# A two-layer graph kernel: the values' cast, products and low halves of a head moved into that head's own turn on ScalarE and VectorE

## The chip, the cores and the metric

One core of one Trainium2 chip runs the whole kernel. The metric is the device time of one execution in microseconds (us). TensorE is written PE, VectorE DVE, ScalarE ACT, GpSimd POOL and SyncE SP, as the profile writes them.

## The reference

Two layers on N = 2048 nodes with D = 512 features, each with a normalisation and a residual:

```
h = relu(layernorm(x));  x = x + elu(attention(h) @ W_out + b_out)
h = relu(layernorm(x));  x = x + quantised_graph_layer(h, adj)

attention: seq = (h @ W_seq) in 16 heads of 32
  scores[h,i,j] = leaky_relu(s1[h,i] + s2[h,j], 0.2), masked by adj[i,j]
  hidden[i,h,:] = sum_j softmax_j(scores) * seq[j,h,:]
```

Only the attention's loop over the 16 heads is touched by the change.

## The kernel before, in words

The exponential of a leaky score is one of two products of a term of i and a term of j, and which of the two it is depends on the sign of s1 + s2. So for each head the kernel makes a 0/1 mask of 2048 x 2048 (is s1 + s2 positive, and is there an edge), and PE multiplies it, and the adjacency itself, by a small matrix of values. These values are 16 tiles of 128 x 132, stored as a high and a low half in 16 bits.

**The mask buffers.** `masks` has two slots, head h using slot h % 2, and each head is worked in four groups g of four key tiles. Of the 16 tiles ACT makes 12 in an even head and 11 in an odd one (`ACT_OF`, line 69), by a sigmoid of 128 x 2048 (line 499), and DVE makes the other 4 or 5 (line 724). In group 3 DVE makes one tile in an even head and two in an odd one. When a group's tiles are there, DVE cuts them with the adjacency (`adjacency`, line 732), and that frees PE for the group (`masks_ready`). PE frees a group of a slot for the head after next by `mask_free`.

**The values.** `value_products(h)` (DVE, line 768) writes the products into `vtmp`, `value_high(h)` (ACT, line 471) casts them to the high halves, and `value_low(h)` (DVE, line 774) subtracts and writes the low halves. `vparts` and `vtmp` have two buffers each, by h % 2. PE waits in group 0 of head h for `staged` to reach h + 1, which `value_low(h)` raises.

**PE.** In each group it goes through eight PSUM banks, two query tiles in each, four keys, and two matmuls for each (lines 948 and 952). So a head is 4 groups x 8 banks x 8 = 256 pairs of matmuls. In group 0 it waits at each bank for `evac_done`: DVE must have reduced that bank of the head before (`evacuate`, line 741). In group 3 it reports each bank as it fills (`bank_full`), and the last by `mask_free`. PE's loop over heads is a hardware loop with four heads in its body (`BODY`, line 64).

**The order on DVE** is written out by hand. In head h, for each g: own mask tiles, in g >= 2 two evacuations of head h - 1, the cut with the adjacency, in g >= 2 two more evacuations; in g = 0 then the products, and in g = 3 the low halves. So in group 2 banks 0 and 1 stand before the cut and 2 and 3 behind it, and in group 3 banks 4 and 5 before it and 6 and 7 behind it. After g = 3 comes `combine(h - 1)` (lines 754 to 761), and then the odd jobs of some heads (`wout_low` in head 4, line 710, among them).

**The order on ACT** is, for each g, a wait for the group to be free and its sigmoids; the cast stands behind the sigmoids of g = 2 and is that of head h + 1. From head 2's values on, it first waits until PE has finished the last head that read the same buffer:

```
if h >= 2:
    act.wait_ge(mask_free, (h - 1) * UG)
act.activation(values[:, h % 2, :, 0], vtmp[:, h % 2], ACT.Copy).then_inc(high_ready, 1)
```

**SP** loads a row of s1 for each head (`row_load`, line 281), when the cuts of the head before last are done. Between rows 4 and 5 it waits for `wout_low` (`wo_ready`) and loads a weight into the buffer that this has read.

Of the kernel before, what the change touches and what calls it, by code (L numbers as in the profile page):

```python
# [34 lines left out]
def gat_block_kernel(nc, x, adj, w_seq, a1, a2, w_out, b_out, adj_sf, w_l1, wgt_alpha, act_alpha, act_alpha2, out):  # L35
# [19 lines left out]
    H = D // DH  # L55
# [6 lines left out]
    UG = NT // JG  # L62
# [9 lines left out]
    def act_tiles(h, g):  # L72
        return range(g * JG, g * JG + ACT_OF[h % 2][g])
# [10 lines left out]
    with ExitStack() as ctx:  # L84
# [102 lines left out]
        def sems(names):  # L187
            return [ctx.enter_context(nc.semaphore(n)) for n in names.split()]
# [17 lines left out]
        staged, region_left, mask_free, act_masks, masks_made, masks_ready = sems(  # L206
            "staged region_left mask_free act_masks masks_made masks_ready")
# [221 lines left out]
        def _(act):  # L429
# [36 lines left out]
            def value_high(h):  # L466

                act.wait_ge(scaled, h + 1)
                if h >= 2:
                    act.wait_ge(mask_free, (h - 1) * UG)  # L470
                act.activation(values[:, h % 2, :, 0], vtmp[:, h % 2], ACT.Copy).then_inc(high_ready, 1)  # L471

            def wout_high():

                act.wait_ge(zback_ready, 1)
                act.activation(wout16[:, :, 0, :], wstage3, ACT.Copy, scale=pc("wo_scale")).then_inc(wo_high, 1)

            def weight_sum():

                act.wait_ge(w1_in, 16)  # L480
                act.activation(wqflat, wstage, ACT.Copy, accum_out=pc("w1_sum")).then_inc(w1_sum_ready, 1)

            def weight_squares():

                act.wait_ge(w1_nmean_ready, 1)
                act.wait_ge(w1_sum_ready, 1)
                act.activation(wqflat, wstage, ACT.Square, bias=pc("w1_nmean"), accum_out=pc("w1_ss")).then_inc(w1_ss_ready, 1)

            value_high(0)
            for h in range(H):  # L490
                act.wait_ge(s1row_in[h % SLOTS], 16 * (h // SLOTS + 1))
                act.wait_ge(negs_ready, 2)
                for g in range(UG):
                    if h >= SLOTS:
                        act.wait_ge(mask_free, (h - SLOTS) * UG + g + 1)
                    elif h or g:
                        act.wait_ge(region_left, 1)
                    for key in act_tiles(h, g):
                        act.activation(masks[:, h % SLOTS, key, :], s1row[:, h % SLOTS, :], ACT.Sigmoid,  # L499
                                       bias=sharps[:, key, h:h + 1], scale=SHARP, saturate=False).then_inc(act_masks, 1)  # L500
                    if g == 2 and h + 1 < H:
                        value_high(h + 1)
                if h == 3:
                    wout_high()
                if h == 6:
                    weight_sum()
                if h == 8:
                    weight_squares()
# [49 lines left out]
        def _(dve):  # L558
# [135 lines left out]
            def wout_peak():  # L694

                dve.wait_ge(wout_in, 16)
                dve.tensor_reduce(pc("wo_part"), wstage3, AX_XY, ALU.max, apply_absolute_value=True).then_inc(wo_part_ready, 1)
# [15 lines left out]
            def layer2_scales():  # L713

                dve.wait_ge(params_ready, 1)
                link(dve.tensor_scalar(fscale[:], empty[:], -1.0, 1.0, ALU.mult, ALU.add))
                dve.tensor_scalar(fscale[:], fscale[:], pc("out_scale"), None, ALU.mult)
                dve.wait_ge(brow_in, 16)
                dve.tensor_scalar(brow[:], brow[:], -1.0, None, ALU.add)

            def own_masks(h, g):

                for key in dve_tiles(h, g):
                    dve.tensor_scalar(masks8[:, h % SLOTS, key, :], s1row[:, h % SLOTS, :], negs[:, key, h:h + 1],  # L724
                                      float(ONE8), ALU.is_ge, ALU.mult).then_inc(masks_made, 1)

            def adjacency(h, g):

                tiles = slice(g * JG, (g + 1) * JG)
                dve.wait_ge(masks_made, dve_count(h, g))  # L730
                dve.wait_ge(act_masks, act_count(h, g))
                dve.tensor_tensor(masksw[:, h % SLOTS, tiles], masksw[:, h % SLOTS, tiles], adjTw[:, tiles],  # L732
                                  ALU.bitwise_and).then_inc(masks_ready, 1)

            def evacuate(h, b):

                if b < NB - 1:
                    dve.wait_ge(bank_full, h * (NB - 1) + b + 1)
                else:
                    dve.wait_ge(mask_free, (h + 1) * UG)  # L740
                dve.tensor_reduce(sums[:, h % 2, QB * b:QB * (b + 1)].rearrange("p q a c -> p (q a) c"),  # L741
                                  bank[b][:, 0:QB * HC].rearrange("p (k l c) -> p k c l", k=QB * 2, l=2),
                                  AX_X, ALU.add).then_inc(evac_done, 1)
# [3 lines left out]
            def combine(h, tiles):  # L747

                combines[0] += 1
                n = combines[0]  # L750
                count = tiles.stop - tiles.start
                part = sums[:, h % 2, tiles]
                dve.wait_ge(evac_done, NB + h * NB + tiles.stop // QB)
                dve.tensor_tensor(part, part, uvals[:, tiles, h, :].unsqueeze(3).to_broadcast([P, count, 2, C]), ALU.mult
                                  ).then_inc(comb_mul, 1)
                dve.wait_ge(comb_mul, n)
                dve.tensor_tensor(comb[:, tiles], part[:, :, 0, :], part[:, :, 1, :], ALU.add).then_inc(comb_add, 1)
                dve.wait_ge(comb_add, n)
                dve.reciprocal(rden[:, tiles], comb[:, tiles, DH]).then_inc(rden_done, 1)
                dve.wait_ge(rden_done, n)  # L760
                dve.tensor_tensor(seqh[:, tiles, h, 0:DH], comb[:, tiles, 0:DH],  # L761
                                  rden[:, tiles].unsqueeze(2).to_broadcast([P, count, DH]), ALU.mult).then_inc(r_free, 1)

            def value_products(h):

                if h >= 2:
                    dve.wait_ge(staged, h - 1)
                dve.tensor_tensor(vtmp[:, h % 2], seqh[:, :, h, :].unsqueeze(1).to_broadcast([P, 2, NT, C]),
                                  expab[:, :, :, h].unsqueeze(3).to_broadcast([P, 2, NT, C]), ALU.mult).then_inc(scaled, 1)

            def value_low(h):

                dve.wait_ge(high_ready, h + 1)
                dve.tensor_tensor(values[:, h % 2, :, 1], vtmp[:, h % 2], values[:, h % 2, :, 0], ALU.subtract
                                  ).then_inc(staged, 1)

            value_products(0)
            for h in range(H):
                dve.wait_ge(s1row_in[h % SLOTS], 16 * (h // SLOTS + 1))
                for g in range(UG):  # L780
                    if h >= SLOTS:
                        dve.wait_ge(mask_free, (h - SLOTS) * UG + g + 1)
                    elif h or g:
                        dve.wait_ge(region_left, 1)
                    own_masks(h, g)
                    if h and g >= 2:
                        for b in (4 * g - 8, 4 * g - 7):
                            evacuate(h - 1, b)
                    if h == 0 and g == 0:
                        value_low(0)  # L790
                    adjacency(h, g)
                    if h and g >= 2:
                        for b in (4 * g - 6, 4 * g - 5):
                            evacuate(h - 1, b)
                    if g == 0 and h + 1 < H:
                        value_products(h + 1)
                    if g == UG - 1 and h + 1 < H:
                        value_low(h + 1)
                if h:
                    combine(h - 1, slice(0, NT))  # L800
                if h == 1:
                    layer2_scales()
                    wout_peak()
                if h == 2:
                    wout_scales()
                if h == 4:
                    wout_low()
                if h == 9:
                    quantise_weights()
# [245 lines left out]
```

## Time and profile before

| | |
|---|---|
| median of 3 runs | 740.61 us |
| all three | 733.99, 740.61, 742.49 us |
| the profiled execution's own time | 734.86 us |
| its span, first to last instruction | 733.0 us |
| granted clock of TensorE, mean over the span | 0.937 |
| busy: PE, DVE, ACT, POOL | 591.2, 542.4, 514.6, 99.1 us |

The rows are of the one profiled execution. 1.00 of granted clock is 2.4 GHz and 0.50 is 1.2 GHz. A busy engine is not the same as a bound: over the loop of the heads (from 124.8 to 592.6 us) PE, DVE and ACT all work most of the time and each of them waits for another. In a timeline row the first number is the start in us, the second the length, and what stands in brackets is the idle time of that engine just before and what ended it. A group of n like instructions is one row with xn.

### The profile page before, as it was taken

The numbers are of one execution on the slowest core, as the hardware profiler recorded it, in microseconds if no ns is written. First come the engines' busy times: TensorE is split into PE (matmuls) and PEld (weight loads), VectorE is DVE, ScalarE is ACT, GpSimd is POOL, SyncE is SP. The second block draws the span as 40 slices with busy tenths as digits, with TensorE's granted clock in tenths as the row PEclk, the third lists the DMA queues.
The fourth block names the chain that finished last, engine by engine and source line by source line (L and its number), as shares of the span: only waits on it lengthen the run. The fifth ranks groups of instructions, "written<-read, shape, count | busy, mean of one in ns | idle before, by whom it ended". The sixth has DMA issues, their size and how long they took to land.

```text
span 733.0 us, 21671 instructions
## 1 busy us (share of the span) xinstructions
PE 591.2 (81%) x9669; PEld 495.2 (68%) x9669; DVE 542.4 (74%) x682; ACT 514.6 (70%) x392; POOL 99.1 (14%) x179
## 2 busy tenths in 40 slices
PE   0579981959798783969879879879869988999998
PEld 0445651959698683969879869779769954444443
DVE  3899966689778628967868988859868458998322
ACT  4578938997969339797978976967978036887200
POOL 2644522000000000000002000000000025553000
PEclk9999995979998995989999999999989999999999
DMA  7467823101100040110110110101100600000121
GB/s 264 161 225 274 282 83 116 59 2 60 59 3 3 4 174 1 60 59 3 60 61 3 60 59 3 59 13 51 60 2 3 232 2 0 3 0 1 72 85 74
DMA packets 14528, 51.18 MB, mean 70 GB/s; under 512 B 2272, under 2 KB 2528, under 8 KB 10336
## 3 DMA queue, kind: packets, MB, share of 16 engines
q1 hardware_dynamic: 14432, 49.72, 18.9%
q8 instruction: 82, 1.34, 0.8%
q14 instruction: 14, 0.11, 0.1%
HBM read 45.39 MB, written 4.33 MB: 68 GB/s over the span
## 4 chain that ended last, share of the span: by engine, by line
PE 49%; DVE 19%; ACT 18%; issue 8%; DMA 3%; POOL 2%; SPq 0%; DVEq 0%; ACTq 0%; POOLq 0%
PE bank L948 24%; ACT region L499 16%; PE bank L952 12%; PE bank L965 7%; DVE region L732 6%; PE bank L920 2%; DMA s1row<-s_rows 2%; DVE sums L741 1%; DVE vparts L855 1%; DVE region L823 1%; DVE lnst L825 1%; DVE region L835 1%; PE bank L1016 1%; DMA region<-in_L_gnn_W_seq 1%; DVE adjT L657 1%
## 5 line engine op out<-in xcount | busy, mean ns | idle before, releaser
L948 PE MATMUL bank<-vparts,region 128*128 128x132 f16 x4096 | 389.1, 227 | 93.4 <-DVE sums L741 66.9
L948 PEld LDWEIGHTS bank<-vparts,region 128*128 128x128 fp8e4 x4096 | 380.7, 100 | 96.1 <-issue 96.0
L952 PE MATMUL bank<-vparts,adjT 128*128 128x66 f16 x4096 | 388.3, 197 | 0.0
L952 PEld LDWEIGHTS bank<-vparts,adjT 128*128 128x128 fp8e4 x4096 | 375.6, 100 | 1.4 <-issue 1.4
L499 ACT ACTIVATE region<-s1row,sharps 128x2048 fp8e4<-128x2048 f32 x184 | 350.2, 1988 | 19.9 <-DMA s1row<-s_rows 19.9
L732 DVE TENSOR_TENSOR region<-region,adjT 128x2048 uint32<-128x2048 uint32 x64 | 146.5, 2290 | 73.0 <-ACT region L499 72.2
L724 DVE TENSOR_SCALAR region<-s1row,negs 128x2048 uint8<-128x2048 f32 x72 | 91.4, 1279 | 11.6 <-DMA s1row<-s_rows 11.6
L741 DVE TENSOR_REDUCE sums<-bank 128x132 f32<-128x264 f32 x128 | 50.0, 424 | 26.7 <-PE bank L952 26.7
L471 ACT ACTIVATE vparts<-vtmp 128x1056 f16<-128x1056 f32 x16 | 18.0, 1124 | 61.3 <-PE bank L952 60.9
L965 PE MATMUL bank<-region,adjT 128*128 128x512 f16 x256 | 56.1, 379 | 0.0
L1016 PE MATMUL bank<-wout,region 128*128 128x512 f16 x192 | 47.4, 400 | 0.0
L413 POOL TENSOR_TENSOR vparts<-seqh,vparts 128x512 f16<-128x512 f32 x16 | 18.2, 1142 | 205.8 <-ACT vparts L516 205.8
L965 PEld LDWEIGHTS bank<-region,adjT 128*128 128x128 fp8e4 x256 | 25.1, 98 | 30.2
L920 PE MATMUL bank<-region,vtmp 128*128 128x512 f16 x192 | 44.3, 380 | 0.0
L860 DVE SCALAR_TENSOR_TENSOR s1row<-bank,fscale,region 128x512 f32<-128x512 f32 x16 | 11.7, 749 | 35.1 <-PE bank L965 35.1
L1016 PEld LDWEIGHTS bank<-wout,region 128*128 128x128 f16 x192 | 19.4, 102 | 24.0 <-issue 4.6
L899 PE MATMUL bank<-identh,region 128*128 128x128 f16 x128 | 10.6, 231 | 29.3 <-POOL region L389 29.2
L447 ACT ACTIVATE region<-region 128x2048 f16<-128x2048 f32 x16 | 30.3, 1896 | 3.8 <-DMA region<-in_adj 3.8
L899 PEld LDWEIGHTS bank<-identh,region 128*128 128x128 f16 x128 | 8.3, 103 | 33.4 <-issue 24.4
L920 PEld LDWEIGHTS bank<-region,vtmp 128*128 128x128 f16 x192 | 17.9, 98 | 19.1 <-issue 0.3
L516 ACT ACTIVATE vparts<-seqh 128x512 f16<-128x512 f32 x16 | 9.8, 621 | 26.2 <-DVE seqh L761 26.2
L542 ACT ACTIVATE region<-bank 128x1024 f16<-128x1024 f16 x16 | 16.4, 1022 | 15.6 <-PE bank L993 15.6
(129 smaller groups left out, 561.0 us busy)
## 6 DMA issues: line engine op xcount, KB each, us to landing
region<-in_adj SPq DMA_DIRECT2D x16, 1024.0 KB, 5.1
s1row<-s_rows SPq DMA_DIRECT2D x16, 1024.0 KB, 4.7
region<-in_x SPq DMA_DIRECT2D x16, 256.0 KB, 3.2
region<-in_x SPq DMA_DIRECT2D x4, 1024.0 KB, 9.8
out_x<-s1row SPq DMA_DIRECT2D x16, 256.0 KB, 2.0
region<-in_L_gnn_W_seq SPq DMA_DIRECT2D x1, 1024.0 KB, 6.8
vparts<-in_L_gnn_W_out SPq DMA_DIRECT2D x1, 1024.0 KB, 8.9
vparts<-in_L_gnn_weight SPq DMA_DIRECT2D x1, 1024.0 KB, 5.4
```

The costliest lines, as they stand in the source:

```text
L413: pool.tensor_tensor(heads_of(hid16[:, t % 2, 1]), seqh[:, t, :, 0:DH], heads_of(hid16[:, t % 2, 0]), ALU.subtract).then_inc(hid_low, 1)
L447: act.activation(adjb[:, b, :], adjf[:, b, :], ACT.Copy, accum_out=deg[:, t:t + 1]).then_inc(adj_cast, 1)
L499: act.activation(masks[:, h % SLOTS, key, :], s1row[:, h % SLOTS, :], ACT.Sigmoid, bias=sharps[:, key, h:h + 1], scale=SHARP, saturate=Fal ...
L724: dve.tensor_scalar(masks8[:, h % SLOTS, key, :], s1row[:, h % SLOTS, :], negs[:, key, h:h + 1], float(ONE8), ALU.is_ge, ALU.mult).then_in ...
L732: dve.tensor_tensor(masksw[:, h % SLOTS, tiles], masksw[:, h % SLOTS, tiles], adjTw[:, tiles], ALU.bitwise_and).then_inc(masks_ready, 1)
L741: dve.tensor_reduce(sums[:, h % 2, QB * b:QB * (b + 1)].rearrange("p q a c -> p (q a) c"), bank[b][:, 0:QB * HC].rearrange("p (k l c) -> p ...
L899: ins = pe.transpose(bank16[u % 2][:, part * KC + c, :], h16[:, u % 2, part, c * P:(c + 1) * P], identh[:])
L920: ins = pe.matmul(bank[2 + u % 2][:], hT[:, u % HB, a, c, :], wseq16[:, c, b, 0:D], start=c == 0 and n == 0, stop=c == KC - 1 and n == 2)
L948: pe.matmul(bank[b][:, q * HC:(q + 1) * HC], masks[:, j % SLOTS, key, tile], vparts[:, j % 2, key, :], start=key == 0 and q == 0, stop=Fal ...
L952: ins = pe.matmul(bank[b][:, q * HC + 2 * C:(q + 1) * HC], adjT8[:, key, tile], vparts[:, j % 2, key, 2 * C:HC], start=False, stop=key == ...
L965: ins = pe.matmul(bank[t % 8][:], adjT8[:, jt, t * P:(t + 1) * P], supq[:, jt, :], start=jt == 0, stop=jt == NT - 1)
L1016: ins = pe.matmul(bank[2 + u % 2][:], hidT[:, u % 2, a, c, :], wout16[:, c, b, :], start=c == 0 and n == 0, stop=c == KC - 1 and n == 2)
```

## The change

All three steps that make the values of head h stood in head h - 1 and now stand in head h. On ACT the cast moves from behind the sigmoids of group 2 to ahead of those of group 3, behind group 3's own wait. Its own wait on `mask_free` is dropped; group 3's wait asks for the same count. On DVE the products follow the cut of group 0 of head h, and the low halves follow the evacuations of group 3 of head h. Head 0's values are made as before. The instructions and their number are the same, and no buffer changes.

```diff
             def value_high(h):
                 act.wait_ge(scaled, h + 1)
-                if h >= 2:
-                    act.wait_ge(mask_free, (h - 1) * UG)
                 act.activation(values[:, h % 2, :, 0], vtmp[:, h % 2], ACT.Copy).then_inc(high_ready, 1)
...
+                    if h and g == UG - 1:
+                        value_high(h)
                     for key in act_tiles(h, g):
                         act.activation(masks[:, h % SLOTS, key, :], s1row[:, h % SLOTS, :], ACT.Sigmoid,
                                        bias=sharps[:, key, h:h + 1], scale=SHARP, saturate=False).then_inc(act_masks, 1)
-                    if g == 2 and h + 1 < H:
-                        value_high(h + 1)
...
-                    if g == 0 and h + 1 < H:
-                        value_products(h + 1)
-                    if g == UG - 1 and h + 1 < H:
-                        value_low(h + 1)
+                    if h and g == 0:
+                        value_products(h)
+                    if h and g == UG - 1:
+                        value_low(h)
```

## Rows read from the trace of the kernel before

**Rows 1.** The table of waits: who waited for whom, us, times, longest.
```profile
DVE region L732 <- ACT region L499: 72.2, 26, 6.0
PE bank L948 <- DVE sums L741: 66.9, 25, 12.6
ACT vparts L471 <- PE bank L952: 60.9, 12, 6.1
...
PE bank L948 <- issue: 11.1, 5, 3.4
```

**Rows 2.** Timeline of PE, head 9: the 129th and 193rd matmul of line 948.
```profile
414.53 0.22 PE L948 MATMUL bank<-vparts,region 128*128 128x132 f16 x1
...
420.19 0.22 PE L948 MATMUL bank<-vparts,region 128*128 128x132 f16 x1
```

**Rows 3.** Timeline of PE, head 11: its first matmul, and its first in bank 6.
```profile
455.74 0.22 PE L948 MATMUL bank<-vparts,region 128*128 128x132 f16 x1
...
463.78 0.27 PE L948 MATMUL bank<-vparts,region 128*128 128x132 f16 x1 [3.64 <-DVE sums L741]
```

**Rows 4.** Timeline of ACT at the same boundary of heads.
```profile
456.00 1.13 ACT L471 ACTIVATE vparts<-vtmp 128x1056 f16<-128x1056 f32 x1 [6.07 <-PE bank L952]
```

**Rows 5.** Timeline of DVE at the same boundary of heads.
```profile
450.99 0.43 DVE L741 TENSOR_REDUCE sums<-bank 128x132 f32<-128x264 f32 x1 [1.52 <-PE bank L952]
...
454.93 2.47 DVE L724 TENSOR_SCALAR region<-s1row,negs 128x2048 uint8<-128x2048 f32 x2
457.32 0.76 DVE L741 TENSOR_REDUCE sums<-bank 128x132 f32<-128x264 f32 x2
461.00 2.29 DVE L732 TENSOR_TENSOR region<-region,adjT 128x2048 uint32<-128x2048 uint32 x1 [2.92 <-ACT region L499]
463.21 0.77 DVE L741 TENSOR_REDUCE sums<-bank 128x132 f32<-128x264 f32 x2
```

**Rows 6.** Timeline of DVE, head 1, groups 2 and 3.
```profile
157.20 2.29 DVE L732 TENSOR_TENSOR region<-region,adjT 128x2048 uint32<-128x2048 uint32 x1 [1.51 <-ACT region L499]
...
162.48 0.76 DVE L741 TENSOR_REDUCE sums<-bank 128x132 f32<-128x264 f32 x2
163.16 2.28 DVE L732 TENSOR_TENSOR region<-region,adjT 128x2048 uint32<-128x2048 uint32 x1
...
166.04 1.25 DVE L774 TENSOR_TENSOR vparts<-vtmp,vparts 128x1056 f16<-128x1056 f32 x1
```

**Rows 7.** Timeline of ACT, head 0: the cast of head 1's values.
```profile
133.28 1.11 ACT L471 ACTIVATE vparts<-vtmp 128x1056 f16<-128x1056 f32 x1
```

**Rows 8.** Timeline of DVE, heads 4 and 5: the late s1 row.
```profile
253.29 1.25 DVE L774 TENSOR_TENSOR vparts<-vtmp,vparts 128x1056 f16<-128x1056 f32 x1
...
257.38 2.35 DVE L710 SCALAR_TENSOR_TENSOR wout<-vparts,par,wout 128x2048 f16<-128x2048 f32 x1
268.76 1.29 DVE L724 TENSOR_SCALAR region<-s1row,negs 128x2048 uint8<-128x2048 f32 x1 [9.04 <-DMA s1row<-s_rows]
...
294.85 1.24 DVE L774 TENSOR_TENSOR vparts<-vtmp,vparts 128x1056 f16<-128x1056 f32 x1
```

**Rows 9.** Timeline of PE: matmuls of line 948 in heads 1, 3, 6, 13 and 14.
```profile
155.50 0.27 PE L948 MATMUL bank<-vparts,region 128*128 128x132 f16 x1 [5.95 <-DVE sums L741]
...
222.10 0.27 PE L948 MATMUL bank<-vparts,region 128*128 128x132 f16 x1 [3.64 <-DVE sums L741]
...
228.01 0.27 PE L948 MATMUL bank<-vparts,region 128*128 128x132 f16 x1
...
323.05 0.27 PE L948 MATMUL bank<-vparts,region 128*128 128x132 f16 x1 [5.53 <-DVE sums L741]
...
326.98 0.27 PE L948 MATMUL bank<-vparts,region 128*128 128x132 f16 x1
...
520.00 0.22 PE L948 MATMUL bank<-vparts,region 128*128 128x132 f16 x1 [3.63 <-DVE sums L741]
...
552.23 0.29 PE L948 MATMUL bank<-vparts,region 128*128 128x132 f16 x1
```

## The prediction

> **What bounds the kernel now.** I read the table of waits first, then one boundary of heads on the three engines' timelines. The table has a ring in it: ACT waits 60.9 us for PE, DVE 72.2 us for ACT, PE 66.9 us for DVE [rows 1]. The boundary between heads 10 and 11 shows it turn. PE starts head 11 at once, at 455.74 [rows 3]; call this moment, when head h - 1 is all issued and head h could start, T. Only now may ACT cast head 12's values: it starts at T + 0.26 after 6.07 us of idling [rows 4], and head 11's last sigmoids are queued behind the cast. So DVE's cut of head 11's group 3 waits 2.92 us, until 461.00, and the evacuation of bank 6 stands behind it, at 463.21 [rows 5]. PE, by then at bank 6 of group 0, has waited 3.64 us [rows 3]. In an even head, with one more sigmoid, it is 5.53 [rows 9]. So ACT's cast sets the loop's pace, by way of a cut and an evacuation that are merely behind it in order.
>
> PE alone would need little: a group takes 420.19 - 414.53 = 5.66 us at clock 1.00, a head 22.6 [rows 2].
>
> **The change, part by part.** No instruction is added or removed; all effects are of order.
>
> *The cast.* It leaves its place ahead of group 3's last sigmoids of the head before, and with it goes ACT's wait for PE's newest head. In its new place group 3's own wait, for an older head, covers it. What is late next on ACT? The cast now waits for this head's products, and group 3's sigmoids are queued behind it. Counted from the T of the head before: DVE ends the low halves at +6.4 (below), `combine` alone takes 257.38 - 253.29 - 1.17 = 2.9 [rows 8], one mask tile 1.2 [rows 5], a cut 2.2, the products, of the low halves' shape, 1.25 [rows 6]: +14. Cast and two sigmoids took 461.00 - 456.00 = 5.0 [rows 4, 5], with a third 6.9: +21. DVE wants them more than one head of PE later, at +31. Ten us of cover: I cost the cast at nothing, and the wait of the cut for ACT is gone.
>
> *The products.* They move past the end of a head, within the same queue of DVE. DVE had 1.52 us to spare ahead of evacuation 0 [rows 5] and the loop gets longer below, so I cost them at nothing.
>
> *The low halves.* This is the price. They were made a whole head early; now they are the last thing on DVE behind evacuation 7 of the head before, and PE may not begin head h without them. So I count DVE's string from T, with the waits for ACT taken out. Evacuation 0 waits for PE's bank and starts at 450.99, T - 4.75; the group 3 tiles start at 454.93, T - 0.81 [rows 3, 5]. Two tiles (odd head) last till 457.32, T + 1.58. Evacuations 4 and 5 take 163.16 - 162.48 = 0.68, the cut and evacuations 6 and 7 take 166.04 - 163.16 = 2.88 (head 1 shows them without a wait), the low halves 1.25 [rows 6]: T + 6.39. From the end of an evacuation to PE's start are 463.78 - (463.21 + 0.43) = 0.14 [rows 3, 5]. So PE loses 6.53 us ahead of an odd head, and with one tile less, 1.20, 5.33 ahead of an even one. Its own loop jump (11.1 us in five waits, the longest 3.4 [rows 1]) passes inside that.
>
> Two heads differ. *Head 1*: nothing was ahead. Its group 2 cut waited for ACT until 157.20, and its low-halves slot came 8.84 later [rows 6]; ACT is now about 1.0 earlier, as the 1.11 us cast at 133.28 is gone from in front [rows 7]. So PE starts at 156.2 + 8.84 + 1.25 + 0.14 = 166.4. Head 0 ended its issue at 149.4 (155.50 less 5.95 and 0.16, explained next) [rows 9]: 17.0 lost. *Head 5*: SP's row 5 stands behind `wout_low`. From T of head 4, the low halves start at 5.14 - 1.20 = 3.94, `wout_low` 4.09 later, the row lands 11.38 after that, and the slot of the low halves comes 26.09 after landing [rows 8]; with 1.39, PE starts head 5 at +46.9. Head 4 ends at 5.33 + 22.6 + 1.9 = +29.8: 17.1 lost.
>
> *Sum of waits.* A bracket runs from the end of the last matmul; counted from when the next could have started, each loses 0.16 more. Before, from head 1 on: 66.9 + 11.1 + 30 x 0.16 = 82.8 us [rows 1]. After: 17.0 + 17.1, seven even heads x 5.33 = 37.3, six odd x 6.53 = 39.2: 110.6. That is +27.8.
>
> *The clock.* After an idle stretch PE often runs at 1.2 GHz for a while: after the 5.53 us wait 25 matmuls of line 948, from 323.05 to 326.98, start 0.163 apart in place of 0.088 [rows 9], which loses 0.075 each. In heads 1 to 15 I count 278 such, the first at 155.50 and the last at 552.23 [rows 9]: 20.9 us. After the change each head starts behind a single wait of 5 us or more. The nearest row is that of 5.53 us, so I take 25 for each of 15 heads: 28.1 us, +7.2. The bounds are 0, as after the 3.63 us wait at 520.00, and 37, as in head 3 from 222.10 to 228.01 [rows 9]: -20.9 to +20.7.
> The Trainium skill speaks against the change here: its page "TensorE: Matmul & The Clock Gate" (HAM oscillation) says that a matmul stream which waits between tiles is throttled again at each wait and pays the slow start every time. By that rule all 15 heads pay, as I took it; the wait at 520.00, which cost nothing, doesn't agree with so plain a rule.
>
> The sum against the profiled execution: 734.86 + 27.8 + 7.2 = 769.9 us. The median shown is 5.75 above that execution, which would give 775.6; I say 772.
>
> **The rivals.**
> *The clock doesn't fall.* The waits grow as forecast, but one wait at the end of a head, in place of one in mid-head and others, leaves the clock alone. Then 28.1 goes: 742. For it: the 3.63 us wait at 520.00 had no slow matmul behind it. Against: those of 5.53 and 5.95 us had them from the first matmul on [rows 9], and the new waits are of that size.
> *ACT falls behind.* If the cast's new wait for the products uses up the ten us of cover, each us beyond adds 13 over the 13 usual heads; 1.5 us beyond gives 790. It needs DVE's `combine` and first group to be far longer than their rows.
> *Faster: the ring was all there was.* ACT is freed, DVE is done with the cut and banks 4 and 5 at T, and only evacuation 7 and the low halves stand open: 0.26 + 0.43 + 1.25 + 0.14 = 2.1 us a head. Then the waits are 34.1 + 13 x 2.1 + 3 x 1.5 (where the loop jump is longer) = 66, or -17; the clock falls in heads 1 and 5 only, -17: 701. It decides with the string's end: 35 us over 13 heads are 2.7 each, so it must end by T + 3.2 on average in place of 5.9. For it: the biggest waits in the table all go. Against: cut 2 and the group 3 tiles are queued behind evacuations 0 and 1, which waited for PE at T - 4.75 and can't be early.
> The Trainium skill's rule ("Perfetto Trace Analysis", Optimization Strategy) is to find what releases the gaps of the bound engine and make it start sooner; for PE that release is the evacuation behind the cut, and this rival is what the rule alone would promise. No row here shows a boundary without the ring at work.
> *The change does nothing.* The low halves come just when PE would have waited anyway: within 5 us of 735. Against: PE now waits at bank 0, with no banks to do meanwhile.
>
> **How the numbers follow.** The forecast with its own bounds on the clock and the two bases has 0.82; the clock that doesn't fall 0.06, ACT behind 0.05, faster 0.04, nothing 0.03. The range: the clock between 10 and 35 matmuls a head moves the sum by -17 and +11, the base by up to 6 upward. From 753 to 787, of which the lowest end needs both the low base and the short count: I take 755 to 788; it leaves out the rivals. Within 1% (733 to 748 on the median, about what these runs can tell apart) lie the last case and part of the first rival: 0.05; faster 0.04, slower 0.91.
>
> **What would show it.** Right: before each head's first matmul a wait of about 5.2 and 6.4 us in turn, put down to the low halves (line 774's new place) and not to an evacuation; no wait in mid-head; the cut's waits for ACT and the cast's for PE gone from the table, while the cast waits for the products and DVE's wait ahead of evacuation 0 grows from 1.5 to about 6 us; two waits of some 17 us, ahead of heads 1 and 5; a lower mean clock. Wrong: waits shorter than 4 us (the string runs differently), or a cut that still waits for ACT in the usual heads (the cover is short), or clock 1.00 throughout the loop.

## The result and the profile after

The changed kernel takes 775.84 us (775.02 to 777.94) against 741.55 us (733.99 to 744.08) before: a ratio of 1.0484, 95% interval 1.0404 to 1.0565. It is slower, within the range and 3.8 us from the forecast. Its profiled execution took 777.94 us, with a span of 776.2 us and a granted clock of 0.903. Line numbers of the loop are two lower now: 946 and 950 are PE's matmuls, 730 the cut, 739 the evacuation, 772 the low halves, 469 the cast, 766 the products.

The table of waits after the change (who waited for whom, us, times, longest), beside [rows 1]:

```profile
DVE sums L739 <- PE bank L950: 115.4, 30, 17.1
PE bank L946 <- DVE vparts L772: 109.8, 15, 17.1
ACT vparts L469 <- DVE vtmp L766: 68.2, 11, 13.3
...
DVE region L730 <- ACT region L499: 21.9, 10, 4.6
```

The ring is gone: the cast waits for the products in place of PE, and the cut's wait for ACT has fallen from 72.2 to 21.9 us, all of it in heads 0, 1 and 5. In its place stands one line: PE waits 15 times, once a head, for the low halves. DVE, formerly late, now waits 115.4 us for PE, and all but the last 18 us of that is idle time just before the string that PE will wait for.

PE's timeline after, first matmuls of heads 1, 5, 10 (even) and 11 (odd), which answer to [rows 3, 9]:

```profile
171.34 0.27 PE L946 MATMUL bank<-vparts,region 128*128 128x132 f16 x1 [16.90 <-DVE vparts L772]
...
304.45 0.27 PE L946 MATMUL bank<-vparts,region 128*128 128x132 f16 x1 [17.05 <-DVE vparts L772]
...
456.97 0.27 PE L946 MATMUL bank<-vparts,region 128*128 128x132 f16 x1 [5.30 <-DVE vparts L772]
...
488.43 0.27 PE L946 MATMUL bank<-vparts,region 128*128 128x132 f16 x1 [6.47 <-DVE vparts L772]
```

The waits stand at a head's first matmul, not at bank 6, and alternate by the one mask tile. DVE's timeline ahead of head 10 shows the string; its rows answer to [rows 5]. PE issued the last pair of head 9 at 451.42, so T is 451.51:

```profile
446.76 0.43 DVE L739 TENSOR_REDUCE sums<-bank 128x132 f32<-128x264 f32 x1 [3.89 <-PE bank L950]
447.46 0.43 DVE L739 TENSOR_REDUCE sums<-bank 128x132 f32<-128x264 f32 x1 [0.27 <-PE bank L950]
447.81 2.28 DVE L730 TENSOR_TENSOR region<-region,adjT 128x2048 uint32<-128x2048 uint32 x1
450.01 0.76 DVE L739 TENSOR_REDUCE sums<-bank 128x132 f32<-128x264 f32 x2
450.69 1.28 DVE L722 TENSOR_SCALAR region<-s1row,negs 128x2048 uint8<-128x2048 f32 x1
451.89 0.76 DVE L739 TENSOR_REDUCE sums<-bank 128x132 f32<-128x264 f32 x2
452.57 2.28 DVE L730 TENSOR_TENSOR region<-region,adjT 128x2048 uint32<-128x2048 uint32 x1
454.77 0.76 DVE L739 TENSOR_REDUCE sums<-bank 128x132 f32<-128x264 f32 x2
455.45 1.24 DVE L772 TENSOR_TENSOR vparts<-vtmp,vparts 128x1056 f16<-128x1056 f32 x1
```

From evacuation 0 to the low halves nothing waits, apart from bank 1's 0.27 us. Half of this string, two evacuations, a cut, two more evacuations and a mask tile's start, passes while PE is still busy; from 451.51 on PE is out of work. The cast of head 10 had long been made, at 438.24:

```profile
438.24 1.13 ACT L469 ACTIVATE vparts<-vtmp 128x1056 f16<-128x1056 f32 x1 [13.30 <-DVE vtmp L766]
```

The stretches of heads 10 and 11, each from T to T (busy time and count of each engine, granted clock, DMA share, GB/s):

```profile
451.50:481.80 30.30, 25.00 (x516) 24.88 (x513) 21.83 (x23) 27.96 (x16) 0.00 (x0) 0.89 0.11 37
481.80:512.90 31.10, 24.63 (x516) 24.51 (x513) 23.01 (x24) 21.54 (x13) 0.00 (x0) 0.89 0.10 36
```

The clock is 0.89 in both. Head 10 starts with 29 matmuls of line 946 at the wider spacing of [rows 9], head 11 with 25. Such matmuls are called slow below; heads 1 to 15 have 402 of them.

### The profile page after: what moved, and what is told of

It reads as the page before. It is cut to its first block, busy times and chain, and to the rows that moved or that the text cites. A ratio compares the mean times of both kernels' runs of the same rounds, so it can differ in the third digit from the quotient of the medians.

```text
span 776.2 us, 21672 instructions
## 1 busy us (share of the span) xinstructions
PE 598.5 (77%) x9669; PEld 504.4 (65%) x9669; DVE 540.0 (70%) x682; ACT 514.6 (66%) x392; POOL 101.5 (13%) x179
## 4 chain that ended last, share of the span: by engine, by line
PE 49%; DVE 28%; ACT 8%; issue 7%; DMA 4%; POOL 2%; SPq 0%; DVEq 0%; POOLq 0%; ACTq 0%
PE bank L946 25%; PE bank L950 13%; DVE region L730 9%; PE bank L963 7%; ACT region L499 7%; DVE sums L739 4%; DVE region L722 3%; DVE vparts L772 2%; PE bank L918 2%; DMA s1row<-s_rows 2%; DVE vparts L853 1%; DMA region<-in_x 1%; DVE region L821 1%; DVE lnst L823 1%; DVE region L833 1%
## 5 line engine op out<-in xcount | busy, mean ns | idle before, releaser
L946 PE MATMUL bank<-vparts,region 128*128 128x132 f16 x4096 | 396.1, 229 | 125.2 <-DVE vparts L772 109.8
L946 PEld LDWEIGHTS bank<-vparts,region 128*128 128x128 fp8e4 x4096 | 388.2, 102 | 127.1 <-issue 127.1
L950 PE MATMUL bank<-vparts,adjT 128*128 128x66 f16 x4096 | 395.6, 199 | 0.0
L950 PEld LDWEIGHTS bank<-vparts,adjT 128*128 128x128 fp8e4 x4096 | 380.9, 101 | 0.0
L730 DVE TENSOR_TENSOR region<-region,adjT 128x2048 uint32<-128x2048 uint32 x64 | 146.4, 2287 | 22.8 <-ACT region L499 21.9
L739 DVE TENSOR_REDUCE sums<-bank 128x132 f32<-128x264 f32 x128 | 50.3, 424 | 115.4 <-PE bank L950 115.4
L469 ACT ACTIVATE vparts<-vtmp 128x1056 f16<-128x1056 f32 x16 | 18.0, 1125 | 70.9 <-DVE vtmp L766 68.2
L963 PEld LDWEIGHTS bank<-region,adjT 128*128 128x128 fp8e4 x256 | 25.1, 98 | 30.2
L897 PE MATMUL bank<-identh,region 128*128 128x128 f16 x128 | 10.7, 231 | 34.3 <-POOL region L389 34.3
```

Source lines behind the costliest of these rows:

```text
L897: ins = pe.transpose(bank16[u % 2][:, part * KC + c, :], h16[:, u % 2, part, c * P:(c + 1) * P], identh[:])
L946: pe.matmul(bank[b][:, q * HC:(q + 1) * HC], masks[:, j % SLOTS, key, tile], vparts[:, j % 2, key, :], start=key == 0 and q == 0, stop=Fal ...
L950: ins = pe.matmul(bank[b][:, q * HC + 2 * C:(q + 1) * HC], adjT8[:, key, tile], vparts[:, j % 2, key, 2 * C:HC], start=False, stop=key == ...
L963: ins = pe.matmul(bank[t % 8][:], adjT8[:, jt, t * P:(t + 1) * P], supq[:, jt, :], start=jt == 0, stop=jt == NT - 1)
```

## The experiments

The theory: VectorE's string from evacuation 0 on now ends in the low halves, PE may not start a head before that, and so the place of the low halves alone is the price. The main rival: the cast's new place behind the products costs the time, with ScalarE's 68 us of waiting as the sign. Each time below is the median of four runs; the ratio is to the kernel before, run beside it on the same chip. There the kernel before took 737.71 to 738.25 us, against 741.55 beside the changed kernel, so differences between two times below are good to some 4 us.

**1. The low halves ahead of group 3's mask tiles** (on the changed kernel):

```diff
+                    if h and g == UG - 1:
+                        value_low(h)
                     own_masks(h, g)
...
-                    if h and g == UG - 1:
-                        value_low(h)
```

> The changed kernel with one move: the low halves of head h stand on VectorE ahead of group 3's own mask tiles instead of behind evacuation 7. Theory (PE waits at the head's start only for the string of VectorE work that now ends in the low halves): the low halves end 0.4 us after T, PE starts each head at about T + 0.5 and waits at bank 6 by 0.2 us (even head) or 1.4 us (odd head), so 13 usual heads lose about 1.3 us each in place of 6; heads 1 and 5 lose some 11 to 13 us each in place of 17; the clock loses half of what it did. About 690 us, 680 to 705. Rival (what costs is the cast in its new place, behind the products, with ScalarE waiting 68 us for them): the cast hasn't moved, so the time stays near 776 us.

Measured: 695.16 us, ratio 0.941 (0.9372 to 0.9449). One move of one instruction per head takes 80 us off the changed kernel and makes it faster than the one before. PE's timeline, heads 7 and 8:

```profile
325.48 0.22 PE L946 MATMUL bank<-vparts,region 128*128 128x132 f16 x1 [0.52 <-DVE vparts L772]
331.00 0.22 PE L946 MATMUL bank<-vparts,region 128*128 128x132 f16 x1 [1.12 <-DVE sums L739]
352.71 0.22 PE L946 MATMUL bank<-vparts,region 128*128 128x132 f16 x1 [3.17 <-issue]
```

PE starts head 7 after 0.52 us and waits 1.12 at bank 6, close to the 0.5 and 1.4 expected. The third row is PE's loop jump, ahead of head 8; the expectation forgot that it is no longer hidden there. Ahead of heads 1 and 5 the first matmuls come 10.5 and 12.5 us later than they could. There are 154 slow matmuls in heads 1 to 15 in place of 402; nearly all are in the six heads that start 3 us or more after they could (1, 4, 5, 8, 10 and 12, with 16 to 34 each). The cast and the products stand where the change put them, and the cast's waits for the products fall from 68.2 to 15.3 us by themselves, so the rival is out.

**2. The low halves alone moved** (on the kernel before):

```diff
-                    if g == UG - 1 and h + 1 < H:
-                        value_low(h + 1)
+                    if h and g == UG - 1:
+                        value_low(h)
```

> The kernel before with one step of the change alone: the low halves of head h are made in head h, behind evacuation 7; products and cast stay in head h - 1, with the cast's wait for PE. Theory: the ring of before stays, and the low halves now wait behind it, so PE starts a head 11.4 us (even) or 9.5 us (odd) after T; with about 18 and 17 us ahead of heads 1 and 5 some 172 us of waits in place of 83, and as much of low clock as in the changed kernel: 836 us, 815 to 850. Rival (the cast's and products' new place is the cost, the low halves are small): near 741 us.

Measured: 833.0 us, ratio 1.1289 (1.1247 to 1.133). PE's first matmuls of heads 9 and 10:

```profile
457.30 0.27 PE L948 MATMUL bank<-vparts,region 128*128 128x132 f16 x1 [9.47 <-DVE vparts L774]
...
493.76 0.27 PE L948 MATMUL bank<-vparts,region 128*128 128x132 f16 x1 [11.37 <-DVE vparts L774]
```

These are the 9.5 and 11.4 us expected. The low halves' move alone costs about 95 us (833.0 against 737.96 beside it); the moves of the cast and the products, which take the ring out, give 57 of them back (833.0 to 775.84). Experiment 3, on the same chip, differs from this run by the cast's move alone and is at 775.24, so those 57 us are the cast's. So the change is a gain and a loss, and the loss is larger. The gain is shown only on top of the loss: the low halves need the cast, so the cast can't move to the next head without them.

**3. The products back in the head before** (on the changed kernel):

```diff
-                    if h and g == 0:
-                        value_products(h)
+                    if g == 0 and h + 1 < H:
+                        value_products(h + 1)
```

> The changed kernel with the products back in the head before (head h makes those of head h + 1 in its group 0). Theory: the products had cover of some ten us, so nothing moves: 776 us, 770 to 782, while ScalarE's 68 us of waiting for the products go to another wait of ScalarE. Rival (the cast waits too long for the products): the time falls toward 741 us.

Measured: 775.24 us, ratio 1.0505 (1.0476 to 1.0535); no difference from the changed kernel. The table of waits:

```profile
PE bank L946 <- DVE vparts L772: 107.9, 15, 16.7
...
ACT region L499 <- PE bank L950: 50.2, 7, 8.5
```

Of the cast's 68.2 us of waiting for the products 0.4 are left. ACT waits elsewhere, 50.2 us for PE to free a group of masks, a line that the changed kernel's table doesn't have, and PE's line hardly moves. The largest wait on ScalarE after the change cost nothing.

**4. The low halves twice, in place** (on the changed kernel):

```diff
+            def value_low_again(h):
+
+                dve.wait_ge(high_ready, h + 1)
+                dve.tensor_tensor(values[:, h % 2, :, 1], vtmp[:, h % 2], values[:, h % 2, :, 0], ALU.subtract).then_inc(prep_chain, 1)
+                dve.wait_ge(prep_chain, 5 + h)
...
                     if h and g == UG - 1:
+                        value_low_again(h)
                         value_low(h)
```

> The changed kernel with the low halves computed twice in a row in 15 heads, at the end of group 3 (the same numbers written twice). Theory: 15 x 1.25 us = 18 us of extra work on the path, with about 1 us of handing over more: 795 us, 790 to 802, and PE's wait ahead of a head grows from 5.3 and 6.5 to about 6.5 and 7.7 us. Rival (VectorE has idle time, and the wait is set by ScalarE or the clock): 776 us.

Measured: 795.28 us, ratio 1.076 (1.0715 to 1.0805): 19.4 us more than the changed kernel, 1.3 for each of 15 heads, the length of one such instruction.

```profile
PE bank L953 <- DVE vparts L772: 128.0, 15, 18.4
```

PE's wait grows by 128.0 - 109.8 = 18.2 us, or 1.2 a head. Line 772 here is still the low halves, line 953 PE's matmul.

**5. The products twice, in place** (on the changed kernel):

```diff
+            def value_products_again(h):
+
+                if h >= 2:
+                    dve.wait_ge(staged, h - 1)
+                dve.tensor_tensor(vtmp[:, h % 2], seqh[:, :, h, :].unsqueeze(1).to_broadcast([P, 2, NT, C]),
+                                  expab[:, :, :, h].unsqueeze(3).to_broadcast([P, 2, NT, C]), ALU.mult).then_inc(prep_chain, 1)
+                dve.wait_ge(prep_chain, 5 + h)
...
                     if h and g == 0:
+                        value_products_again(h)
                         value_products(h)
```

> The changed kernel with the products computed twice in a row in 15 heads, in their place in group 0 (the same numbers written twice, 1.25 us each time and a wait between). Theory: VectorE has some 6 us to spare ahead of evacuation 0 and the cast some ten, so it costs nothing: 776 us, 772 to 781. Rival (VectorE as a whole binds the loop, so any work on it counts): 15 x 1.25 us more, 795 us, as much as when the low halves are doubled.

Measured: 776.1 us, ratio 1.0497 (1.0456 to 1.0537): no difference from the changed kernel, where the same VectorE time, spent in group 3 of the head, cost 19.4 us. In its table of waits PE's line stays and DVE's own wait for PE pays:

```profile
DVE sums L739 <- PE bank L959: 102.4, 30, 17.1
PE bank L955 <- DVE vparts L772: 108.3, 15, 17.5
```

DVE had 115.4 us of such waits, and 13.0 of them are gone here; another 4.5 come out of its waits for ACT and for s1 rows. So VectorE as a whole is not what limits the changed kernel; only its string behind evacuation 0 is.

**6. The idle stretch filled with matmuls** (on the changed kernel):

```diff
                         if g == 0:
+                            pe.wait_ge(evac_done, head * NB + 1)
+                            for n in range(80):
+                                pe.matmul(bank[0][:, 320:448], identh[:], identh[:], start=n == 0, stop=n == 79,
+                                          skip_group_check=True)
                             pe.wait_ge(staged, head + 1)
```

> The changed kernel with 80 idle-time matmuls (identity by identity, into columns of bank 0 that nobody reads) ahead of PE's wait for the low halves in every head, so that PE works through most of each wait. Theory: the waits themselves stay (a head still starts 5.3 or 6.5 us after T), but the clock has no idle stretch of 5 us to fall after: of the 402 slow matmuls of line 946 in heads 1 to 15 only those of heads 1 and 5 and some others stay, which is 20 to 28 us back: 752 us, 745 to 760. Rival (the slow matmuls don't come from the idle stretch but from the load at the head's start, as any head's first group): no change, 776 us, or slower if the 80 matmuls outlast the wait.

Measured: 755.95 us (754.03 to 762.44), ratio 1.0269 (1.0187 to 1.035): 20 us back, with 1,280 matmuls added. The stretch of heads 9 and 10, then the added matmuls ahead of heads 10 and 8 (line 939):

```profile
410.00:471.30 61.30, 56.86 (x1227) 56.40 (x1224) 52.77 (x54) 47.84 (x27) 0.00 (x0) 1.00 0.11 41
...
436.90 4.63 PE L939 MATMUL bank<-identh 128*128 128x128 f16 x80
442.24 0.22 PE L950 MATMUL bank<-vparts,region 128*128 128x132 f16 x1 [0.71 <-DVE vparts L772]
...
380.58 4.71 PE L939 MATMUL bank<-identh 128*128 128x128 f16 x80 [2.75 <-issue]
```

The clock there is 1.00 in place of 0.89. The slow matmuls fall from 402 to 67, of which 46 are in heads 1 and 5. Odd and even heads still start about 6.5 and 5.3 us after they could, except heads 1 and 5 (13.0 and 15.0) and heads 4, 8 and 12 (7.5 to 9.2). In these three the loop jump comes first, 2.75 to 2.89 us as the last row shows, and the 80 matmuls run only after it and outlast the wait for the low halves. So the term of the clock is a price of the idle stretch by itself: 335 slow matmuls fewer are 25 us at 0.075 each, of which the added matmuls take some back, in those three heads and ahead of head 0, where they take 6.3 us.

**7. Cast and low halves both off the boundary**, meant to beat both (on the changed kernel; the products go back to the head before, as in experiment 3):

```diff
+                    if h and g == 2:
+                        if h >= 2:
+                            act.wait_ge(mask_free, (h - 1) * UG)
+                        value_high(h)
                     for key in act_tiles(h, g):
...
+                    if h and g == 2:
+                        value_low(h)
                     own_masks(h, g)
...
-                    if h and g == 0:
-                        value_products(h)
-                    if h and g == UG - 1:
-                        value_low(h)
+                    if g == 0 and h + 1 < H:
+                        value_products(h + 1)
```

> A version meant to beat both: products in the head before (as before the change), the cast in its own head ahead of group 2's sigmoids with its wait for the head before last, the low halves ahead of group 2's own mask tiles. Theory: low halves and cast are both off the boundary, so PE starts at T, waits at bank 6 by 0 us (even) or 0.7 us (odd), and the loop is near what each of PE (22.6 us a head), ScalarE (22.9) and VectorE (22.3) needs; heads 1 and 5 lose about what they did before the change: 683 us, 672 to 700. Rival (VectorE or ScalarE, each nearly full, binds with waits between them): 700 to 730 us.

Measured: 683.19 us (682.87 to 689.76), ratio 0.9271 (0.9215 to 0.9327). Its stretches of heads 9, 13 and 14:

```profile
372.90:396.30 23.40, 22.77 (x516) 22.65 (x514) 23.13 (x24) 23.40 (x14) 0.00 (x0) 1.00 0.14 48
472.60:496.00 23.40, 22.77 (x516) 22.65 (x514) 23.03 (x24) 23.12 (x13) 0.00 (x0) 1.00 0.14 48
496.00:518.60 22.60, 22.60 (x516) 22.60 (x514) 20.73 (x22) 11.18 (x7) 0.00 (x0) 1.00 0.01 3
```

These heads take 22.6 to 23.4 us, against 30.3 and 31.1 above, and in heads 9 and 13 PE, DVE and ACT are each busy for nearly all of it. What is left of waits in the usual heads:

```profile
377.97 0.22 PE L948 MATMUL bank<-vparts,region 128*128 128x132 f16 x1 [0.63 <-DVE sums L741]
...
448.57 0.27 PE L948 MATMUL bank<-vparts,region 128*128 128x132 f16 x1 [2.94 <-issue]
```

The first is bank 6 of an odd head (0.7 expected); the second is the loop jump again. Heads 2, 7 and 10 wait up to 1.5 us at a bank besides.

## Why the prediction was right, point by point

**The string behind evacuation 0** was the heart of it, and held row by row: 5.33 and 6.53 us forecast, 5.43 to 5.46 and 6.62 to 6.68 measured from matmul to matmul. The 0.1 us more is the handing over: PE starts 0.28 us after the end of the low halves (456.69 to 456.97), where the 0.14 of an evacuation was taken. That none of the string can start early was argued from the order on DVE; the rows show DVE idle ahead of evacuation 0 in 13 heads, until PE has filled the bank at T - 4.75. Experiment 1 shows that group 3's part of the string is what PE waits for: moving the low halves ahead of it, and nothing else, brings 80 us.

**Heads 1 and 5**: 17.0 and 17.1 forecast, 17.1 and 17.2 measured. That head 5 came out so close is partly luck: the s1 row landed 11.9 us after `wout_low` in place of 11.4, but head 4 also ended 0.5 us later.

**The cast at no cost and the products at no cost**: experiments 3 and 5 show it for the products. For the cast, the cut ahead of head 10 waited for nothing, and experiment 1 keeps the cast's new place and is fast. The cover was about as counted: three sigmoids behind the cast end 20.9 us after the T of the head before (+21 forecast) in the usual even heads, 11.3 us before the cut starts, with 7.5 us left ahead of head 10. So the rival of ACT falling behind is out.

**Waits in sum**: 110.6 forecast; the 15 starts add to 112.2. The 11.1 us of "issue" before the change were all read as the loop jump. Only three of the five waits stand where the loop jumps, ahead of heads 4, 8 and 12; the sum is the same, since none of the five is left after the change.

**The clock** was mis-sized a little: 25 slow matmuls a head forecast, 402 / 15 = 27 measured, so 30.2 us in place of 28.1. Heads 1 to 15 have 23 to 30 each, so each of the 15 waits has a slow start behind it. The Trainium skill's page "TensorE: Matmul & The Clock Gate" (HAM oscillation) tells of a kernel that pays the slow start anew after each of its waits. The changed kernel's trace agrees with that. The rival of a clock that doesn't fall is out, and experiment 6 shows what it would have been worth: the kernel without most of the slow matmuls is 20 us faster and still slower than before.

**The sum**: the loop, from its first matmul to its last, grew from 592.6 - 124.8 = 467.8 us to 635.7 - 129.6 = 506.1, by 38.3; 35.0 were forecast, and the 1.6 us more of waits and 2.0 of clock are the difference. The profiled execution differs by 43.1, but 4.8 of that lies ahead of the loop, in a stretch that the change doesn't touch. The medians differ by 34.3; that this is so near to 35.0 is partly luck, as the runs of the kernel before lie 10 us apart.

**Of the signs named**, DVE's wait ahead of evacuation 0 was expected at about 6 us and is 7.4 to 8.0 us ahead of most such strings, 4.62 in head 2 and 3.89 in the one shown, where the weight's quantising in head 9 had used some of it:

```profile
354.25 0.43 DVE L739 TENSOR_REDUCE sums<-bank 128x132 f32<-128x264 f32 x1 [7.94 <-PE bank L950]
...
477.06 0.43 DVE L739 TENSOR_REDUCE sums<-bank 128x132 f32<-128x264 f32 x1 [8.02 <-PE bank L950]
```

The table of waits still has one wait of the cast put down to PE, 2.7 us in head 3; it ended as the products did.

**The rival on the other side** named the right condition: it becomes true when the string ends by about T + 3.2. In experiment 1 most usual heads start 0.7 us after T, and the kernel is at 695 us.

## What to carry to other kernels

When an instruction is moved in a hand-written order, count what stands between the last wait ahead of its new place and itself: all of that is now ahead of whoever waits for it. A large wait in the table can go and the kernel be slower, when its removal is bought with a step on a boundary; the two are worth trying one by one, as the gain of 57 us and the loss of 95 us here only showed apart. And idle time of an engine is cover only ahead of the waits that it stands before: the same 1.25 us on VectorE cost 0 before evacuation 0 and 1.3 us a head behind it.

## What had not been expected of the hardware

PE's hardware loop jump, hidden in the changed kernel, comes out in the faster ones: 3.17 us ahead of head 8 in experiment 1 and 2.94 ahead of head 12 in experiment 7, put down to no other engine. The start of the loop moved by some us between profiled executions (124.8 before, 129.6 after, with the code ahead of it the same, and 125.4 to 128.8 in the seven experiments), which is as large as most of the scatter among the runs of one kernel.
